# A serial tail cut into quarters, and a start with work moved between ScalarE and VectorE

**Profile.** One profiled execution on the slowest core, in us unless ns is written; L12 is line 12 of the kernel. 1 busy time (PEld: TensorE's weight loads), 2 busy tenths in 40 slices (PEclk: granted clock), 3 DMA queues, 4 the chain that ended last, 5 costly groups with the idle time before them and its releaser, 6 DMA issues.

```text
span 194.1 us, 3317 instructions; the slowest of 8 cores (193.4 to 194.1 us)
## 1 busy us (share of the span) xinstructions
PE 180.0 (93%) x1179; PEld 155.6 (80%) x1179; DVE 146.0 (75%) x260; ACT 120.1 (62%) x234; POOL 95.4 (49%) x90
## 2 busy tenths in 40 slices
PE   5688998878999999999999999999999999988893
PEld 4564765546789999999999999999999999865682
DVE  0569999996793849989479895888958988266682
ACT  3699899899515656887658876746867225133221
POOL 2129787996304854555845858548583204011400
PEclk9999999999999999999999999999999999999999
DMA  6999990000036986655997556552222100000000
GB/s 167 251 305 328 347 334 17 0 0 0 3 87 194 246 289 164 160 169 165 228 289 190 165 167 161 157 165 59 53 57 58 40 3 2 0 0 3 0 0 27
DMA packets 8671, 24.51 MB, mean 126 GB/s; under 512 B 1352, under 2 KB 1480, under 8 KB 8272
## 3 DMA queue, kind: packets, MB, share of 16 engines
q1 hardware_dynamic: 8368, 23.21, 40.2%
q10 hardware_dynamic: 288, 1.10, 2.5%
HBM read 24.18 MB, written 0.13 MB: 125 GB/s over the span
## 4 chain that ended last, share of the span: by engine, by line
PE 66%; DVE 13%; POOL 8%; issue 5%; ACT 4%; DMA 2%; POOLq 1%; DVEq 0%; ACTq 0%
PE banks L776 22%; PE banks L788 21%; PE banks L774 11%; POOL dBu L306 5%; PE banks L757 4%; DVE hs L972 2%; DMA pa<-in_pa 2%; DVE prod L982 2%; ACT L412 1%; POOL taps L329 1%; DVE work L923 1%; PE banks L678 1%; PE banks L670 1%; POOL rstd L297 1%; DVE stats L908 1%
## 5 line engine op out<-in xcount | busy, mean ns | idle before, releaser
L323 POOL TENSOR_TENSOR wlo<-rawgu,whi 128x512 fp32r<-128x512 f32 x44 | 55.7, 1288 | 38.7 <-ACT whi L434 38.7
L776 PE MATMUL banks<-xsp,whi 128*128 128x256 f32 x352 | 64.1, 283 | 0.0
L776 PEld LDWEIGHTS banks<-xsp,whi 128*128 128x128 f32 x352 | 54.6, 190 | 0.1
L774 PE MATMUL banks<-xsp,wlo 128*128 128x256 f32 x176 | 51.9, 295 | 0.0
L788 PE MATMUL banks<-rawd,work 128*128 128x256 f32 x192 | 44.9, 379 | 0.0
L972 DVE TENSOR_TENSOR_SCAN hs<-banks,dBu 128x512 f32<-128x512 f32 x32 | 38.9, 1217 | 1.5
L540 ACT ACTIVATE work<-banks 128x512 f32<-128x512 f32 x24 | 14.3, 598 | 39.8 <-PE banks L776 34.3
L788 PEld LDWEIGHTS banks<-rawd,work 128*128 128x128 f32 x192 | 34.9, 190 | 3.9
L774 PEld LDWEIGHTS banks<-xsp,wlo 128*128 128x128 f32 x176 | 33.5, 190 | 1.0
L1070 DVE SCALAR_TENSOR_TENSOR work<-work,banks 128x512 f32<-128x512 f32 x24 | 16.5, 688 | 19.5 <-ACT work L540 19.4
L445 ACT ACTIVATE banks<-delta,Aneg 128x255 f32<-128x255 f32 x64 | 27.7, 466 | 2.6 <-DVE hs L972 2.5
(11 more groups left out here) (190 smaller groups left out, 207.4 us busy)
## 6 DMA issues: line engine op xcount, KB each, us to landing
rawgu<-in_experts SPq DMA_DIRECT2D x24, 512.0 KB, 5.4
rawd<-in_experts SPq DMA_DIRECT2D x24, 256.0 KB, 2.9
stage<-in_wffn SPq DMA_DIRECT2D x2, 1024.0 KB, 14.4
stage<-in_wffn ACTq DMA_DIRECT2D x1, 1024.0 KB, 8.0
taps<-in_taps SPq DMA_DIRECT2D x1, 640.0 KB, 6.4
pb<-in_pb SPq DMA_DIRECT2D x1, 489.5 KB, 6.4
pb<-in_pb SPq DMA_DIRECT2D x1, 360.0 KB, 3.9
pa<-in_pa SPq DMA_DIRECT2D x1, 257.5 KB, 3.3
```

The lines of the kernel that those rows point to most:

```text
L323: pool.tensor_tensor(wlo[:, s % NSP, z], rawgu[:, s % NGU, z], whi[:, s % NSP, z].bitcast(F32), ALU.subtract).then_inc(sm("lo_done"), 1)
L774: pe.matmul(to, l4[:, k, g, f], xsp[:, k, 0], start=(k == 0), stop=False)
L776: ins = pe.matmul(to, h4[:, k, g, f], xsp[:, k, i], start=False, stop=(i == 1 and k == KD - 1))
```

**Old kernel.**

| what | value |
|---|---|
| median of three runs | 196.13 us |
| the profiled execution | 195.91 us, span 194.1 us |
| spans of the eight cores | 193.4 to 194.1 us |
| granted TensorE clock, mean per core | 0.998 to 1.0 |
| busy: TensorE, its weight load, VectorE, ScalarE, GpSimd | 180.0, 155.6, 146.0, 120.1, 95.4 us |
| chain that ended last: TensorE, VectorE, GpSimd, issue, ScalarE | 66%, 13%, 8%, 5%, 4% |
| last expert product done, last arithmetic started | 168.5, 191.44 us |
| TensorE's pieces on the chain from 173.17 to 191.34 | 1.15, 0.29, 0.62, 1.26, 1.39, 0.41, 1.06 us: 6.2 us |

**Reference program.**

```python
def ssm(ctx, z, ...):            # 256 tokens, 256 channels, 16 states
    u = silu(conv(in_proj(ctx)) + conv_b)
    dt_lo, Bm, Cm = split(x_proj(u))
    delta = softplus(dt_proj(dt_lo) + dt_b)
    state = state * exp(delta * A) + delta * u * Bm      # scan over the tokens
    return (sum(state * Cm) + D * u) * silu(z)

def h_bitlinear(x, w):
    xq = act_quant(fwht(x))      # scale 127 / max(|x|, 1e-5) per token, rounded, at most 127
    return xq @ weight_quant(w).T

x = x + tanh(g_xattn[0]) * ssm0(ctx, layernorm(x))
x = x + tanh(g_ffn[0]) * experts(layernorm(x))           # top 8 of 64
x = x + tanh(g_xattn[1]) * ssm1(ctx, layernorm(x))
h = layernorm(x)
x = x + tanh(g_ffn[1]) * h_bitlinear(silu(h_bitlinear(h, gate)) * h_bitlinear(h, up), down)   # 256 -> 1024 -> 256
```

**Modification.** In the start, the convolution's first step comes ahead of the gate constants, and VectorE instead of ScalarE copies layer 0's projection. In the tail:

- the layer input's own half is turned by a matrix product with scaled identities (`hident`) straight from `xs`, instead of a transpose of a sum made by VectorE;
- a SiLU per half, with the layer norm as its scale and bias, replaces normalisation, tanh and product; the first Hadamard product waits for each half by itself;
- the first quantisation takes its scale from the reduction alone, with a least value, and the squares for the variance come behind it;
- SiLU, up product, butterfly sums, transposes, high and low parts, inner Hadamard product, rounding and down product go by quarters, in four banks; VectorE does three of the four first-level pieces and GpSimd one, where it was two and two;
- the filler counts change.

```diff
-WARM = [26, 8, 18, 4, 1, 18, 3, 24, 1, 22, 2]
+WARM = [26, 8, 7, 3, 4, 13, 3, 20, 18]
+PIECES = (0, 2, 1, 3)
+TURN = (4, 5, 2, 3)
+Q_LEAST = Q_EPS * LN_EPS ** 0.5 / 127
...
# GpSimd
-            cross(0)
-            cross(1)
+            pool.wait_ge(sm("ffn_b"), 2)
+            pool.tensor_tensor(quarter(fm, 1), quarter(fb, 0), quarter(fb, 1), ALU.subtract).then_inc(sm("mix_sub"), 1)
...
# ScalarE
+            conv_first()
             link(A(gates[:], gates_in, ACT.Tanh))
             A(hgates[:], gates[:], ACT.Copy, scale=0.5).then_inc(sm("gates_ready"), 1)
-            conv_first()
...
-            take_proj(0)
...
+                    for j in range(NT):
+                        ins = A(hident[:, j], ident, ACT.Copy, scale=half[:, j:j + 1])
...
-            act_e.wait_ge(sm("z_ready"), 2)
-            A(zt[:, :, 0:OWN], xn[:, :, 0:OWN], ACT.Tanh, scale=0.5).then_inc(sm("zt_ready"), 1)
-            act_e.wait_ge(sm("had_ready"), 1)
-            A(qs[:, 1:], PS[:, 7, 1:D], ACT.Square, accum_out=tok[:, 7:8]).then_inc(sm("squares_ready"), 1)
+            act_e.wait_ge(sm("nmr_ready"), 2)
+            for j in range(NT):
+                A(zt[:, j, 0:OWN], xn[:, j, OWN:], ACT.Silu, scale=rstd[:, j:j + 1], bias=nmr[:, j:j + 1]).then_inc(sm("zt_ready"), 1)
+            act_e.wait_ge(sm("had_read"), 1)
+            A(sq[:, 1:], PS[:, 7, 1:D], ACT.Square, accum_out=tok[:, 7:8]).then_inc(sm("squares_ready"), 1)
...
-            for q in range(2):
-                act_e.wait_ge(sm("ffn_gu"), 2 * q + 1)
-                A(fth[:, q * 512:(q + 1) * 512], bank(q), ACT.Silu, scale=tok[:, 3:4]).then_inc(sm("ffn_silu"), 1)
+            for p in range(4):
+                act_e.wait_ge(sm("ffn_gu"), 2 * (p // 2) + 1)
+                A(quarter(fth, p), bank(p // 2)[:, (p % 2) * QW:(p % 2 + 1) * QW], ACT.Silu, scale=tok[:, 3:4]).then_inc(sm("ffn_silu"), 1)
+            for i in range(4):
+                act_e.wait_ge(sm("ffn_tr"), i + 1)
+                A(quarter(bThi, i), PS[:, TURN[i], 0:QW], ACT.Copy).then_inc(sm("ffn_bThi"), 1)
...
# TensorE
-            pe.wait_ge(sm("x2own_ready"), 1)
+            pe.wait_ge(sm("hident_ready"), 1)
+            pe.wait_ge(sm("x2_ready"), 1)
             for k in range(KD):
-                ins = pe.transpose(PS[:, 6, k * P:(k + 1) * P], x2[:, k * P:(k + 1) * P], ident)
+                for j in range(NT):
+                    ins = pe.matmul(PS[:, 6, k * P:(k + 1) * P], xs[:, j, k * P:(k + 1) * P], hident[:, j], start=(j == 0), stop=(j == NT - 1))
...
-            pe.wait_ge(sm("yz_ready"), 1)
             for h in range(NH):
+                pe.wait_ge(sm("yz_ready"), h + 1)
                 ins = pe.matmul(PS[:, 7, 0:D], zt[:, h, 0:OWN], had[:, h, :], start=False, stop=(h == NH - 1))
...
+            turn(0)
+            turn(1)
+            hadamard(0, "ffn_bThi", bThi)
+            turn(2)
+            hadamard(1, "ffn_bThi", bThi)
+            turn(3)
+            hadamard(0, "ffn_bTlo", bTlo)
+            hadamard(1, "ffn_bTlo", bTlo)
+            hadamard(2, "ffn_bThi", bThi)
+            hadamard(3, "ffn_bThi", bThi)
+            hadamard(2, "ffn_bTlo", bTlo)
+            hadamard(3, "ffn_bTlo", bTlo)
+            keep_warm(WARM[8], 1)
+            turn_q(0)
+            turn_q(1)
+            ffn_down(0)
+            turn_q(2)
+            turn_q(3)
+            ffn_down(1)
+            ffn_down(2)
+            ffn_down(3).then_inc(sm("ffn_down"), 1)
...
# VectorE
+            def take_proj0():
+                v.wait_ge(sm("proj_done0"), 1)
+                v.tensor_copy(dtlo[:], PS[3 * BC:XP, xp_bank[0], 0:L]).then_inc(sm("dtlo_ready0"), 1)
+                v.tensor_copy(CS[0][:], PS[0:3 * BC, xp_bank[0], 0:L]).then_inc(sm("bc1_ready0"), 1)
...
             norm_stats(xs, NT)
+            take_proj0()
             split_bc(0)
...
+            v.wait_ge(sm("had_ready"), 1)
+            hv = PS[:, 7, 1:D]
+            link(v.tensor_reduce(tok[:, 0:1], hv, AX.X, ALU.max, apply_absolute_value=True))
+            link(v.tensor_scalar(tok[:, 2:3], tok[:, 0:1], 1.0 / 127, Q_LEAST, ALU.mult, ALU.max))
+            link(v.reciprocal(tok[:, 5:6], tok[:, 2:3]))
+            v.tensor_scalar(qs[:, 1:], hv, tok[:, 5:6], ROUND, ALU.mult, ALU.add).then_inc(sm("had_read"), 1)
+            v.wait_ge(sm("had_read"), 1)
+            v.tensor_scalar(q1[:, 1:], qs[:, 1:], -ROUND, 127.0, ALU.add, ALU.min).then_inc(sm("q1_ready"), 1)
             v.wait_ge(sm("squares_ready"), 1)
             v.tensor_scalar(rstd[:, 0:1], tok[:, 7:8], 1.0 / D, LN_EPS, ALU.mult, ALU.add).then_inc(sm("var_ready"), 1)
...
+            for p in range(4):
+                up_mult(p)
+            pair(0, ALU.add, "mix_add")
+            pair(1, ALU.add, "mix_add")
+            v.wait_ge(sm("mix_add"), 2)
+            mix(0, 0, ALU.add)
+            mix(1, 0, ALU.subtract)
+            pair(1, ALU.subtract, "mix_sub_last")
+            v.wait_ge(sm("mix_sub_last"), 1)
+            v.wait_ge(sm("mix_sub"), 1)
+            mix(0, 1, ALU.add)
+            mix(1, 1, ALU.subtract)
+            for i in range(4):
+                v.wait_ge(sm("ffn_bThi"), i + 1)
+                v.tensor_tensor(quarter(bTlo, i), PS[:, TURN[i], 0:QW], quarter(bThi, i).bitcast(F32), ALU.subtract).then_inc(sm("ffn_bTlo"), 1)
...
+            scale_last(2)
+            to_int(0, "ffn_qa", 1)
+            scale_last(3)
+            to_int(1, "ffn_qa", 2)
+            to_int(2, "ffn_qd", 1)
+            to_int(3, "ffn_qd", 2)
```

More of the change, by code:

```diff
@@ L66 @@
 WARM_FIRST = [4, 8, 2, 3]
-WARM = [26, 8, 18, 4, 1, 18, 3, 24, 1, 22, 2]
+WARM = [26, 8, 7, 3, 4, 13, 3, 20, 18]
+PIECES = (0, 2, 1, 3)
+TURN = (4, 5, 2, 3)
+QW = HID // 4
 LN_EPS = 1e-5
 Q_EPS = 1e-5
-TINY = 1e-30
+Q_LEAST = Q_EPS * LN_EPS ** 0.5 / 127
 ROUND = 12582912.0
@@ L200, in flamingo_gated_block @@
         bThi, bTlo = [sb(f"bT{i}", [P, HID], F32R)[:] for i in range(2)]
+        hident = sb("hident", [P, NT, P])
         x2, x3 = us[0][:, 0], us[0][:, 1]
-        qs = delta[0][:, 1]
+        qs, sq = delta[0][:, 1], delta[0][:, 0]
         xT3 = du[0][:].rearrange("p h t -> p (h t)")[:, 0:KD * P].rearrange("p (k t) -> p k t", k=KD)
@@ L208, in flamingo_gated_block, with quarter @@
         qhT = dBu[:, 1].rearrange("p h t -> p (h t)").bitcast(BF16).rearrange("p (k t) -> p k t", k=HB)
+        def quarter(x, i):
+            return x[:, i * QW:(i + 1) * QW]
         def pickrow(n):
@@ L399, in conv_tanh, with take_proj1 @@
                 A(delta[1][:, h], PS[:, in_bank[1][h], 0:L], ACT.Tanh, scale=0.5).then_inc(sm("conv_tanh1"), 1)
[L401 to L409, removed]
+            def take_proj1():
+                act_e.wait_ge(sm("proj_done1"), 1)
+                A(dtlo[:], PS[3 * BC:XP, xp_bank[1], 0:L], ACT.Copy, scale=0.5).then_inc(sm("dtlo_ready1"), 1)
+                A(CS[1][:], PS[0:3 * BC, xp_bank[1], 0:L], ACT.Copy, scale=0.5).then_inc(sm("bc1_ready1"), 1)
+                act_e.wait_ge(sm("bc_ready0"), 1)
+                A(R0[:], PS[0:3 * BC, xp_bank[1], 0:L], ACT.Copy, scale=0.5).then_inc(sm("bc1_ready1"), 1)
             def tables(name):
@@ L498, in _ @@
                 if k == 7:
-                    take_proj(1)
+                    take_proj1()
                 if k in EARLY_HI:
@@ L575, in _ @@
                     A(hadr, had, ACT.Copy).then_inc(sm("hadr_ready"), 1)
+                    for j in range(NT):
+                        ins = A(hident[:, j], ident, ACT.Copy, scale=half[:, j:j + 1])
+                    ins.then_inc(sm("hident_ready"), 1)
             act_e.wait_ge(sm("x2_ready"), 1)
-            A(xn[:, :, OWN:], xs[:, :, 0:OWN], ACT.Copy, scale=half[:, 0:1])
+            A(xn[:, :, OWN:], xs[:, :, 0:OWN], ACT.Copy, scale=half[:, 0:1]).then_inc(sm("zhalf_ready"), 1)
             A(x2, xs[:, 0], ACT.Copy, scale=half[:, 0:1]).then_inc(sm("half0_ready"), 1)
@@ L592, in _ @@
             act_e.wait_ge(sm("tok_ready"), 1)
-            for q in range(2):
-                act_e.wait_ge(sm("ffn_gu"), 2 * q + 1)
-                A(fth[:, q * 512:(q + 1) * 512], bank(q), ACT.Silu, scale=tok[:, 3:4]).then_inc(sm("ffn_silu"), 1)
[L596 to L600, removed]
-            act_e.wait_ge(sm("ffn_scales"), 1)
-            A(fq[:, 0:512], bank(6), ACT.Identity, scale=ft[:, 3:4], bias=rnd[:]).then_inc(sm("ffn_qa"), 1)
-            act_e.wait_ge(sm("ffn_qtr"), 1)
-            A(qhT[:, 0:4].rearrange("p k t -> p (k t)"), PS[:, 4, 0:256].bitcast(BF16), ACT.Copy).then_inc(sm("ffn_qhT0"), 1)
+            for p in range(4):
[4 more added lines that the diff above has]
+                A(quarter(bThi, i), PS[:, TURN[i], 0:QW], ACT.Copy).then_inc(sm("ffn_bThi"), 1)
+            act_e.wait_ge(sm("ffn_scales"), 1)
+            for i in range(2):
+                A(quarter(fq, i), PS[:, 6, i * QW:(i + 1) * QW], ACT.Identity, scale=ft[:, 3:4], bias=rnd[:]).then_inc(sm("ffn_qa"), 1)
+            for i in range(3):
+                act_e.wait_ge(sm("ffn_qtr"), i + 1)
```

(116 more changed lines are left out.)

5 lines of the change are left out of this document (removed).

**Effect.** Faster: a run takes 1.7% less time than it did.

| what | before | after |
|---|---|---|
| median, range | 196.12 us (196.07 to 196.15) | 192.85 us (192.5 to 193.08) |
| ratio, 95% interval | | 0.983 [0.981, 0.985] |
| the profiled execution | 195.91 us, span 194.1 us | 193.02 us, span 191.2 us |
| spans of the eight cores | 193.4 to 194.1 us | 190.1 to 191.2 us |
| granted clock, mean per core | 0.998 to 1.0 | 0.996 to 1.0 |

A forecast was written before the change was run, and what follows sets the result against it. No engine is full where the change acts; serial chains in start and tail bound it, the middle only moves earlier. 0.9 + 0.9 + 0.9 + 0.4 + 0.7 = 3.8 us gives 192.3, plus 0.3 makes 192.6 us, range 191.7 to 193.9.

The forecast's parts named there:

- 0.3 us had been taken back for extra waits: Whole kernel: VectorE nearly gapless and every extra semaphore costing some hundredths, so 0.3 us was added to 192.3, giving 192.6 us.
- Start, forecast 0.9: Before layer 0's scans: gate constants off the path save 0.4 us, VectorE's earlier projection copy 0.5 us; both survive.
- First gated product, forecast 0.9: Tail, up to the layer-1 product: one SiLU per half and an early first half's product save about 0.9 us.
- Quantisation without the squares, forecast 0.9: Tail, quantisation: squares (0.38 us), their read (0.19 us), variance and minimum leave the path, about 0.9 us.
- Up products to the first reduction, forecast 0.4: Tail, second sums: 0.68 us wait for GpSimd, less VectorE's added difference and doubled fixed share; reduction only 0.4 us earlier.
- End in quarters, forecast 0.7: Tail's end: down product, 1.05 us in one piece, overlaps in three of its quarters, saving about 0.7 us.
- The way to slower: Tail: shorter fills drop TensorE's clock from 2.4 to 1.2 GHz, giving 198.8 us; unlikely, slower by over 0.2% 0.03.
- The forecast's price, 6.2 us: Tail, clock fall: the 6.2 us of TensorE's pieces on the chain double, 196.1 - 3.5 + 6.2 = 198.8 us.

**Why the prediction was right in its total, and where its steps were not.**

The forecast was 192.6 us and the time 192.85 us. The main cause of the gain is the one it named: serial steps taken off a chain on which no engine is full, 2.70 us in the tail and 0.73 us in the start. Putting the start alone back cost 0.67 us (193.52 us) and left the stretch between, 153.1 us, unchanged. The total came out partly by luck: four terms were 0.17, 0.39, 0.07 and 0.49 us too large, one was 0.64 us too small, 0.11 us came from a part that had no term, and 0.3 us had been taken back for extra waits.

The start, the share of the moved difference, the end in quarters and the overlap were each put back alone. The quantisation without the squares, and the SiLU in place of tanh and a product, were not: their shares are read from the two traces.

- **Start, forecast 0.9, measured 0.73 on seven of eight cores.** Taking the gate constants out of the way gave 0.35 us; VectorE's copy starts 0.44 us earlier relative to the x projection. Of these 0.44 only 0.35 us arrived: in both kernels the path leads over the second copy and the split of its result to the product of delta and u, and VectorE's two copies take 0.43 and 0.42 us where ScalarE's took 0.38 each. The slowest core kept only 0.27 us. Its eight fillers took 3.62 us where the others took 2.03 to 3.12, and ended 0.6 us behind the first half of u: their matmuls started 0.21 us apart to the last, the pace of 1.2 GHz, where the other cores changed to 0.11 us on the way.
- **First gated product, forecast 0.9, measured 0.51: a mis-sized term.** The forecast gave one sum for the operations that go and for the early start of the first half. With TensorE made to wait for both halves again the stretch grew by 0.31 us, so the early start is worth 0.31 us, the time between the two halves. The other 0.20 us are the shorter chain ahead of it, in which VectorE still stands 0.51 us waiting for the first SiLU.
- **Quantisation without the squares, forecast 0.9, measured 0.83.** As forecast, by the two timelines: 0.38 us of squares, 0.19 us for reading them, the variance and the minimum with their gaps left the path.
- **Up products to the first reduction, forecast 0.4, measured 1.04: the term that was too small.** It counted the wait of VectorE's sums for GpSimd, 0.68 us, and charged the quarters' fixed cost against it. The first second-level sum was done 2.1 us behind the last up product before, and 1.1 us after, because it needs no difference at all: two additions and one sum of 0.42 us each, while transposes start behind it. The difference moved to VectorE is worth 0.53 us of this. With it back on GpSimd no sum waited for GpSimd; but VectorE's addition beside it took 947 ns instead of 420. It started at 178.79 us, GpSimd's operation ended at 179.46, and the addition ended at 179.74. The same is in the trace of before, from the other side: GpSimd's second difference took 1,227 ns against 732 for its first, while VectorE's addition of 0.69 us ran from 180.66 us. In both cases GpSimd's operation ended 0.58 us behind the end of the VectorE addition that had started ahead of it. The Trainium skill, *SBUF — State Buffer*, section "SBUF: two separate sides", says that a GpSimd operation that reads SBUF and a VectorE operation with two SBUF inputs contend for a pair of ports which the first to start holds for its whole instruction, while the other blocks. By that page VectorE's second addition would stand until GpSimd's operation ended and then run. It ended 0.28 us behind it, less than the 0.42 us that it takes alone, so the trace agrees but for a part of the addition that did not have to wait.
- **End in quarters, forecast 0.7, measured 0.21: a mis-sized term.** With the end alone in halves again the tail was 0.20 us longer (193.03 us). The forecast let three quarters of the down product overlap with the copies of its pieces; but the copies of the third and the fourth piece end together (187.80 and 187.82 us), and four of the eight matmuls still come behind them.
- **The way to slower was real, and was avoided.** The forecast held that the granted clock could fall if TensorE idled, and thought it unlikely because the new order keeps TensorE at work. It is the fillers as well, the matmuls whose result nobody reads: without the last 38 of them the clock fell to 1.2 GHz on every core, the tail took 0.75 to 2.1 us longer, and the time was 194.74 us. The forecast's price, 6.2 us for all of TensorE's pieces in the tail at half the pace, was too high, since the clock did not stay down: on six cores it fell behind the first gap, came back and fell again for the end, on the two others for the end alone. The Trainium skill, *TensorE: Matmul & The Clock Gate*, section "What's actually happening", says that half rate is the default and that activity releases it; the rows of that run, 2 us with 0.07 us of work and then 0.56 and 0.50, agree, and so does the pace of the filler matmuls in the start of the kernel, 0.21 us apart and later 0.11.
- **Overlap, not size, makes quarters pay.** With the quarters kept but TensorE made to wait for all sums and for both gated halves, the kernel took 195.74 us, in part because the clock then fell on one to six cores in each execution. On the cores where it stayed up, the part from SiLU to reduction took 7.70 us, against 7.28 in halves before and 6.23 overlapped.

**What to carry to other kernels.**

In a serial tail, count for each engine what it still has to do behind the last piece's arrival; cutting pieces finer moves the end only if that rest shrinks, and here a finer cut without overlap cost more than it saved. Look at which operand the first consumer really needs: the largest gain here came from an order in which the first sum waits for additions alone, with GpSimd's share shrunk until it met VectorE's additions for under 0.1 us. And treat filler matmuls as part of the schedule: whenever waits get shorter or longer, resize them.

**What the runs showed of the hardware that was not expected.**

- An elementwise VectorE operation with both operands in SBUF took 947 instead of 420 ns while GpSimd ran a like one; with one operand in PSUM it stayed at 420 to 422 ns.
- The same gap lowered the clock on some cores and not on others. In the run with all sums awaited, TensorE had no work for 1.36 us on all eight cores and light work for a further microsecond; the clock fell on two cores in the profiled execution and stayed up on the six others. With four fillers instead of eight in the start, where the gaps differed, it fell on the three cores with 1.90 to 2.48 us and on none of the five with 1.12 to 1.79 us.
- A printed granted clock of 1.00 can stand for no record at all. Eight fillers directly behind the input projection took between 2.03 and 3.62 us from core to core in the changed kernel, with 1.00 printed for all; their pace, a matmul every 0.21 us and then every 0.11 us, changed where the core's first clock record begins.
